# GpSimd folds the two sum-of-squares tiles into one, and TensorE reduces that one tile after the up product

## The chip, the cores and the metric

The kernel runs on one core of a Trainium2 chip. The metric is the device time of one execution in microseconds (us). TensorE is written PE in the profile (PEld is its weight load), VectorE is DVE, ScalarE is ACT, GpSimd is POOL and SyncE is SP.

## What is computed

One transformer-like block over x of shape 2 x 4096 x 512. The first half (layer norm, a gated linear recurrence, a residual add) is not touched by the change. The second half is a feed-forward part with ternary weights, and an RMS norm over the 2048 hidden values stands between its two products:

```python
def rms_norm(x):
    eps = jnp.finfo(x.dtype).eps.astype(jnp.float32)
    xf = x.astype(jnp.float32)
    inv = jax.lax.rsqrt(jnp.mean(xf * xf, axis=-1, keepdims=True) + eps)
    return (xf * inv).astype(x.dtype)
...
gate, up = jnp.split(gu, 2, axis=-1)
h = jax.nn.silu(gate) * up
hn = rms_norm(h)
...
h = _layernorm(x, axis=-1) * (1 + cb) + sb
x = x + gb * _L0_ffn_ref(h, L0_ffn_w_gate_up, L0_ffn_w_proj)
```

## The kernel before

The 8192 tokens are worked through in 16 chunks of 512 (256 of each batch), as a software pipeline. Iteration `i` runs the feed-forward part of chunk `c = i`, the recurrence of chunk `i + 1` and the first product of chunk `i + 2`. Iterations 1 to 13 are passes of a hardware loop; -2, -1, 0, 14, 15 and 16 are written out. Within an iteration `hm` counts the 16 tiles of 128 hidden channels. Each engine has its own instruction list in the order in which `iteration` is written for that engine, and semaphores (`sg[...]`) order the engines against each other.

For each `hm` TensorE makes the gate product into PSUM bank `PG` and the up product into bank `PU` (`gate_up`, L448), and then the down projection of an earlier tile into the four banks `Y` (`proj`, L458). ScalarE applies silu (L689), VectorE multiplies (L1076, `hidden`), ScalarE takes the high part and the square (L696, L699), and VectorE takes the low part (L1081).

The RMS factor is applied after the projection, so it is not needed until then. The squares of two neighbouring `hm` tiles are added by a DMA of GpSimd's queue (L1230, `add_squares`) into `ssum`, which holds two tiles of 128 x 512 f32: one for even `hm`, one for odd. (`ssum` is a part of the tile `hid`, and the profile's rows call it `hid`.) `ssum` of a chunk is whole when its last DMA, for `hm` 14 and 15, has landed, in the first `hm` steps of the next iteration.

At `hm == 1` of the next iteration TensorE sums `ssum` over the partitions (`ssq`, L471): for each 128 tokens one matmul per tile with a column of ones, eight f32 matmuls with one moving column, which the profile counts as 16 instructions. `ssq` waits for `sum_done`, and stands between the gate and the up product of `hm` 1. VectorE then scales the sums (L1086, `rms_factor`), GpSimd takes the power -0.5 (L1244, `root`), VectorE polishes it (L759 to L764) and multiplies the four banks `Y` by it (L1099, `finish`), which frees them (`y_free`) for the first projection of the new chunk, at `hm` 2. GpSimd then adds the result to the output by two DMAs (L1251). In iteration 16 only the last two projections and this reduction are left.

Of the kernel before, what the change touches and what calls it, by code (L numbers as in the profile page):

```python
# [21 lines left out]
P = 128  # L22
# [20 lines left out]
def adaln_block(nc, x, a_real, a_imag, W_in, b_in, Wg_x, bg_x, Wg_a, bg_a, W_out, b_out,  # L43
# [3 lines left out]
    ALU, ACT, AX = mybir.AluOpType, mybir.ActivationFunctionType, mybir.AxisListType  # L47
# [3 lines left out]
    with ctx:  # L51
        def sb(name, shape, dt):
            return ctx.enter_context(nc.sbuf_tensor(name, shape, dt))

        def pb(name, dt=f32):
            return ctx.enter_context(nc.psum_tensor(name, [P, 2048 // (4 if dt == f32 else 2)], dt))

        def sem(name):
# [41 lines left out]
        s, ssum = hid[:, 0, :], hid[:, 1:3, :]  # L100
        hb = sb("hb", [P, 2, TOK], f32)
        hr = sb("hr", [P, 4, 2, TOK], f32r)
        ones = sb("ones", [P, 1], f32)
# [34 lines left out]
        PX = [pb("PX0"), pb("PX1")]  # L138
# [18 lines left out]
            "z2_ready", "t2_done", "t2_free", "h2_hi", "h2_lo", "ln1", "ln2",  # L157

            "gate_done", "silu_done", "up_done", "hid_ready", "hid_hi", "hid_sq", "hid_lo", "sum_done",
            "proj_done", "ticked", "ssq_done", "rms", "y_free", "out_added", "x1_stored",  # L160
            "ln1_root", "ln2_root", "rms_root")}


        SUMS = 16 * (HM // 2)
# [5 lines left out]
        def i_is(i, n):  # L170
            return isinstance(i, int) and i == n
# [34 lines left out]
        def rows(t, c, b):  # L206
            return t[b, bass.ds(c * SEQ, SEQ), :].rearrange("(j p) d -> p j d", p=P)
# [98 lines left out]
        def _(pe):  # L306
            mm = nc.tensor.matmul
# [51 lines left out]
            def iteration(i, f, a2, a1, prev):  # L359
                c, a, b = i, i + 1, i + 2  # L360
# [99 lines left out]
                    last.then_inc(sg["proj_done"], 1)  # L460

                def ssq():
                    pe.wait_ge(sg["sum_done"], SUMS * c)

                    if i_is(i, CHUNKS):
                        pe.wait_ge(sg["rms"], RMS * (CHUNKS - 2) + 1)
                    else:
                        pe.wait_ge(sg["t2_free"], KD * (i + 1))
                    for j in range(NT):
                        for n in range(2):  # L470
                            last = mm(PX[0][:, j:j + 1], ssum[:, n, j * P:(j + 1) * P], ones[:, :],  # L471
                                      start=n == 0, stop=n == 1)
                    last.then_inc(sg["ssq_done"], 1)

                for hm in range(HM):
                    if i_is(i, -2):
                        for n in range(6):
                            if hm == MOD_SLOT[n]:
                                modulation(n)
                    h = prep_of(i, hm, QUANTISE)  # L480
                    if h is not None and not a2:
                        prep(h)
                    if a2 and hm == 12:
                        w_out(2)
                        w_out(3)
                    if a2 and hm == 15:
                        t2(0)
                        t2(1)
                    if f:
                        gate_up(hm, 0)  # L490
                    if prev and hm == 1:
                        ssq()
                    if a1 and hm == 12:
                        t1(0)
                        t1(1)
                    if a1 and hm == 13:
                        w_in(0)
                        w_in(1)
                    if a1 and hm == 14:
                        gates(0)  # L500
                        gates(1)
                    if a2 and hm == 15:
                        t2(2)
                        t2(3)
                    if f:
                        gate_up(hm, 1)
                    if a2 and hm == 11:
                        w_out(0)
                        w_out(1)
                    if a1 and hm == 12:  # L510
                        t1(2)
                        t1(3)
                    if a1 and hm == 13:
                        w_in(2)
                        w_in(3)
                    if a1 and hm == 14:
                        gates(2)
                        gates(3)
                    if h is not None and a2:
                        prep(h)  # L520
                    if hm >= 2 and f:
                        proj(c, hm - 2, not prev)
                    if hm < 2 and prev:
                        proj(c - 1, HM - 2 + hm, False)
# [672 lines left out]
        @block.gpsimd  # L1197
        def _(pool):
            G = nc.gpsimd
            for m in (ident, identb, tick):  # L1200
                G.memset(m[:, :], 0.0).then_inc(sg["ident_zeroed"], 1)
            pool.wait_ge(sg["ident_zeroed"], 3)
            for m in (ident, identb):
                G.affine_select(out=m[:, :], in_=m[:, :], compare_op=ALU.not_equal, fill=1.0, base=0,
                                pattern=[[-1, P]], channel_multiplier=1).then_inc(sg["ident_made"], 1)

            def prep(h):

                p = h % 2
                sign = q_s[p].rearrange("p (n g) -> p n g", g=GROUP)  # L1210
                pool.wait_ge(sg["raw_sign"], h + 1)
                pool.wait_ge(sg["scale_made"], h + 1)
                G.tensor_tensor(sign, sign, q_sc[:, p, :].unsqueeze(2).to_broadcast([P, NQ, GROUP]), ALU.mult)\
                 .then_inc(sg["signed_made"], 1)

            def iteration(i, f, a2, a1, prev):
                c, a, b = i, i + 1, i + 2

                def add_squares(hm):
                    pool.wait_ge(sg["hid_sq"], HM * c + hm + 1)  # L1220
                    if hm > 1:
                        pool.wait_ge(sg["sum_done"], SUMS * c + 16 * (hm // 2))
                    elif prev:
                        pool.wait_ge(sg["ssq_done"], c)
                    if hm > 1 or prev:
                        pool.wait_ge(sg["ticked"], HM // 2 * c + hm // 2)
                    G.tensor_tensor(tick[:, :], tick[:, :], tick[:, :], ALU.add).then_inc(sg["ticked"], 1)  # L1227
                    pair = sqr[:, hm % 4 - 1:hm % 4 + 1, :]
                    if hm > 1:
                        G.dma_start(ssum, pair, accum_op=ALU.add).then_inc(sg["sum_done"], 16)  # L1230
                    else:
                        G.dma_start(ssum, pair).then_inc(sg["sum_done"], 16)

                def residual(j):
                    if j == 0:
                        pool.wait_ge(sg["x_again"], 16 * B * (a + 1))
                    pool.wait_ge(sg["y_ready"], NT * a + j + 1)
                    G.tensor_tensor(x1n[:, j, :], x1n[:, j, :], yb[:, j % 2, :], ALU.add).then_inc(sg["x1_ready"], 1)  # L1238

                def root(name, which, step, n):  # L1240
                    if i_is(i, -2):
                        pool.wait_ge(sg["zeroed"], 5)
                    pool.wait_ge(sg[name], n)
                    G.tensor_tensor(nw[:, which, 1, :], nw[:, which, 0, :], mhalf[:, :], ALU.pow)\  # L1244
                     .then_inc(sg[name + "_root"], 1)

                def finish(b):
                    pool.wait_ge(sg["y_free"], NT * (c - 1) + JB * (b + 1))
                    if b == 0:
                        pool.wait_ge(sg["x1_stored"], 16 * B * c)  # L1250
                    G.dma_start(rows(out, i - 1, b), (yb, ev)[b][:, :, :], accum_op=ALU.add)\  # L1251
                     .then_inc(sg["out_added"], 16)

                for hm in range(HM):
                    h = prep_of(i, hm, SCALE)
                    if h is not None:
                        prep(h)
                    if prev and hm == 1:
                        root("rms", 2, c - 1, RMS * (c - 1) + 1)
                        for bb in range(B):  # L1260
                            finish(bb)
                    if a1 and hm == 11:
                        root("ln1", 0, b, LN * b + NT + 7)
                    if a2 and hm == 13:
                        root("ln2", 1, a, LN * a + NT + 7)
                    if a2:
                        if hm == 12:
                            for j in range(NT):
                                residual(j)
                    if f and hm % 2:  # L1270
                        add_squares(hm)
            iterations(pool, iteration)


# [21 lines left out]
```

## Time and profile before

| | us |
|---|---|
| median of three runs (2092.3 to 2094.31) | 2093.62 |
| the profiled execution | 2096.37 |
| its span in the trace | 2094.7 |
| PE busy in the span | 1936.3 (92%) |
| DVE busy | 1555.8 (74%) |
| ACT busy | 1118.8 (53%) |
| POOL busy | 404.3 (19%) |

The time of an execution is its span and what lies around it, here 1.67 us. Busy times are averages over a start of some 270 us, which prepares weights, over the loop, whose passes take 115.1 us each, and over an end. A busy PE is not PE at its peak.

### The profile page before, as it was taken

Reading aid. Unit: us, or ns where it says so; the run is one execution under the profiler, and the core shown is the slowest. Engines: PE = TensorE matmul, PEld = TensorE weight load, DVE = VectorE, ACT = ScalarE, POOL = GpSimd, SP = SyncE. Lnnn points to the kernel's source line nnn. Section 1 sums busy time; section 2 is a strip of 40 time slices with the busy share of each in tenths; the row PEclk is TensorE's granted clock in tenths of the full one; section 3 lists DMA queues with packets and bytes.
Section 4 is the critical chain, followed back from the end, with each engine's and each line's share of the span. In section 5 each row is a group of like instructions: output and inputs, shape, how many; then the busy total and the mean of one; then the engine's idle time right before and its main releaser. Section 6 shows DMA issues by size and latency. Waiting matters only on the chain.

```text
span 2094.7 us, 27246 instructions
## 1 busy us (share of the span) xinstructions
PE 1936.3 (92%) x9186; PEld 1087.6 (52%) x9186; DVE 1555.8 (74%) x2448; ACT 1118.8 (53%) x1754; POOL 404.3 (19%) x425
## 2 busy tenths in 40 slices
PE   6551689999999999999999999999999999999996
PEld 4421245555555555555555555555555555555554
DVE  6859886877869696868778696968777786968532
ACT  5564564637374655646373746555473637454431
POOL 3322312111212111121112121111212121111211
PEclk9665799999999999999999999999999999999998
DMA  6421022323223232323232233323242332323232
GB/s 204 155 66 30 31 71 60 92 61 90 60 70 70 84 66 70 80 59 91 60 90 60 70 70 87 63 70 80 52 98 60 81 65 74 70 60 71 61 71 51
DMA packets 74345, 155.84 MB, mean 74 GB/s; under 512 B 8770, under 2 KB 16962, under 8 KB 74307
## 3 DMA queue, kind: packets, MB, share of 16 engines
q0 software_dynamic: 27136, 83.90, 21.0%
q1 hardware_dynamic: 47170, 71.46, 9.9%
q8 instruction: 21, 0.34, 0.1%
q14 instruction: 18, 0.14, 0.0%
HBM read 54.67 MB, written 33.55 MB: 42 GB/s over the span
## 4 chain that ended last, share of the span: by engine, by line
PE 80%; ACT 6%; DVE 2%; issue 2%; DMA 1%; ACTq 0%; POOL 0%; POOLq 0%; DVEq 0%
PE Y L458 21%; PE PG L448 20%; PE PU L448 20%; PE PX L313 9%; PE PX L390 7%; ACT ev L581 3%; PE PX L471 1%; ACT ra L623 1%; PE PX L364 1%; DMA hid<-sqr 1%; ACT rb L625 1%; DVE rfg L1022 0%; ACT hr L696 0%; ACT sqr L699 0%; DVE small L869 0%
## 5 line engine op out<-in xcount | busy, mean ns | idle before, releaser
L458 PE MATMUL Y<-wpr,hr 128*128 128x512 f32 x2048 | 566.4, 419 | 0.0
L448 PE MATMUL PG<-h,wgu 128*128 128x512 f16 x2048 | 491.9, 381 | 3.3 <-DVE h L935 2.5
L448 PE MATMUL PU<-h,wgu 128*128 128x512 f16 x2048 | 486.4, 380 | 0.1
L458 PEld LDWEIGHTS Y<-wpr,hr 128*128 128x128 f32 x2048 | 385.9, 189 | 104.2 <-issue 0.3
L689 ACT ACTIVATE hid<-PG 128x512 f32<-128x512 f32 x256 | 152.0, 594 | 414.4 <-PE PG L448 414.2
L696 ACT ACTIVATE hr<-hb 128x512 fp32r<-128x512 f32 x256 | 160.9, 629 | 346.4 <-DVE hb L1076 346.1
L1076 DVE SCALAR_TENSOR_TENSOR hb<-PU,hid 128x512 f32<-128x512 f32 x256 | 176.0, 688 | 198.3 <-PE PU L448 198.2
L448 PEld LDWEIGHTS PU<-h,wgu 128*128 128x128 bf16 x2048 | 201.1, 99 | 233.9 <-issue 3.5
L448 PEld LDWEIGHTS PG<-h,wgu 128*128 128x128 bf16 x2048 | 179.8, 98 | 257.9 <-issue 61.4
L1227 POOL TENSOR_TENSOR tick<-tick 128x1 f32<-128x1 f32 x128 | 65.0, 508 | 941.8 <-ACT sqr L699 838.7
L1081 DVE TENSOR_TENSOR hr<-hb,hr 128x512 fp32r<-128x512 f32 x256 | 174.0, 680 | 47.2 <-ACT hr L696 47.2
L313 PE MATMUL PX<-wout,xs 128*128 128x512 f16 x768 | 175.4, 386 | 14.3 <-DVE yb L1063 7.6
L390 PE MATMUL PX<-rfg,win 128*128 128x512 f16 x768 | 172.2, 381 | 0.6 <-DVE rfg L925 0.6
L699 ACT ACTIVATE sqr<-hb 128x512 f32<-128x512 f32 x256 | 157.2, 614 | 0.0
L1244 POOL TENSOR_TENSOR nw<-nw,mhalf 128x4 f32<-128x4 f32 x48 | 55.7, 1159 | 416.4 <-DVE nw L913 276.0
L313 PEld LDWEIGHTS PX<-wout,xs 128*128 128x128 f16 x768 | 74.9, 99 | 108.9 <-issue 9.8
L390 PEld LDWEIGHTS PX<-rfg,win 128*128 128x128 f16 x768 | 75.5, 99 | 91.9 <-issue 1.7
L355 PE MATMUL Y<-identb,h 128*128 128x128 bf16 x192 | 36.1, 282 | 91.2 <-DVE hid L886 90.3
L974 DVE RECIPROCAL rc<-rc 128x256 f32<-128x256 f32 x64 | 109.3, 1729 | 0.0
L930 DVE SCALAR_TENSOR_TENSOR xs<-xri,xs 128x512 f16<-128x512 f32 x64 | 44.1, 692 | 87.5 <-ACT xs L615 87.5
L581 ACT ACTIVATE ev<-PX,mod_shift,mod_scale 128x256 f32<-128x256 f32 x192 | 95.5, 558 | 17.3 <-PE PX L364 16.3
L1238 POOL TENSOR_TENSOR x1n<-x1n,yb 128x512 f32<-128x512 f32 x64 | 81.2, 1269 | 105.9 <-DVE yb L1066 105.9
(164 smaller groups left out, 2407.5 us busy)
## 6 DMA issues: line engine op xcount, KB each, us to landing
hid<-sqr POOLq DMA_DIRECT2D x128, 512.0 KB, 4.5
z<-in_L_attn_x_dram SPq DMA_DIRECT2D x32, 512.0 KB, 4.0
x1n<-in_L_attn_x_dram SPq DMA_DIRECT2D x32, 512.0 KB, 4.1
out_dram<-x1n SPq DMA_DIRECT2D x32, 512.0 KB, 2.8
sqr<-in_L_ffn_w_gate_up_dram SPq DMA_DIRECT2D x32, 256.0 KB, 3.7
out_dram<-yb POOLq DMA_DIRECT2D x16, 512.0 KB, 5.6
out_dram<-ev POOLq DMA_DIRECT2D x16, 512.0 KB, 7.5
sqr<-in_L_ffn_w_proj_dram SPq DMA_DIRECT2D x16, 256.0 KB, 3.3
```

Of the source, the lines that this page charges most:

```text
L313: last = mm(dst, lhs(a, k), rhs(b, k), start=n == 0, stop=n == len(todo) - 1)
L390: last = mm(PX[m % 2][:, :], win[:, p, k, m * P:(m + 1) * P], h1[:, q, k, :], start=k == n == 0, stop=k == KD - 1 and n == 2)
L448: last = mm(bank[:, :], wgu[:, k, up * H + hm * P:up * H + (hm + 1) * P], h2[:, p, k, :], start=k == p == 0, stop=k == KD - 1 and p == 1)
L458: last = mm(Y[j][:, :], hr[:, hm % 4, p, j * P:(j + 1) * P], wpr[:, hm, :], start=hm == p == 0, stop=hm == HM - 1 and p == 1)
L581: last = A(dst[:, cols(bb)], PX[k % 2][:, cols(bb)], ACT.Identity, scale=mod_scale[:, n, k, bb:bb + 1], bias=mod_shift[:, n, k, bb:bb + 1])
L689: A(s[:, :], PG[:, :], ACT.Silu, scale=1.0 / XS).then_inc(sg["silu_done"], 1)
L696: A(hr[:, hm % 4, 0, :], hb[:, hm % 2, :], ACT.Copy).then_inc(sg["hid_hi"], 1)
L699: A(sqr[:, hm % 4, :], hb[:, hm % 2, :], ACT.Square).then_inc(sg["hid_sq"], 1)
L974: V.reciprocal(rc[:, g, cols(bb)], rc[:, g, cols(bb)]).then_inc(sg["inv_ready"], 1)
L1076: V.scalar_tensor_tensor(hb[:, hm % 2, :], PU[:, :], 1.0 / XS, s[:, :], ALU.mult, ALU.mult)\
L1081: V.tensor_tensor(hr[:, hm % 4, 1, :], hb[:, hm % 2, :], hr[:, hm % 4, 0, :], ALU.subtract)\
L1238: G.tensor_tensor(x1n[:, j, :], x1n[:, j, :], yb[:, j % 2, :], ALU.add).then_inc(sg["x1_ready"], 1)
```

## The change

GpSimd gets a new instruction: at `hm == 1`, ahead of `root`, it waits for `sum_done` and adds the two tiles of `ssum` into the first. TensorE's `ssq` waits for that add (`sum_whole`) in place of `sum_done`, does four matmuls on the one tile in place of eight on two, and stands behind the up product of `hm` 1 in place of ahead of it.

```diff
                 def ssq():
-                    pe.wait_ge(sg["sum_done"], SUMS * c)
+                    pe.wait_ge(sg["sum_whole"], c)
...
                     for j in range(NT):
-                        for n in range(2):
-                            last = mm(PX[0][:, j:j + 1], ssum[:, n, j * P:(j + 1) * P], ones[:, :],
-                                      start=n == 0, stop=n == 1)
+                        last = mm(PX[0][:, j:j + 1], ssum[:, 0, j * P:(j + 1) * P], ones[:, :], start=True, stop=True)
                     last.then_inc(sg["ssq_done"], 1)
...
                     if f:
                         gate_up(hm, 0)
-                    if prev and hm == 1:
-                        ssq()
...
                     if f:
                         gate_up(hm, 1)
+                    if prev and hm == 1:
+                        ssq()
...
+                def add_halves():
+                    pool.wait_ge(sg["sum_done"], SUMS * c)
+                    G.tensor_tensor(ssum[:, 0, :], ssum[:, 0, :], ssum[:, 1, :], ALU.add).then_inc(sg["sum_whole"], 1)
+
...
                     if prev and hm == 1:
+                        add_halves()
                         root("rms", 2, c - 1, RMS * (c - 1) + 1)
```

On TensorE, in iteration 14 (the loop's passes are alike), the rows around `hm` 1 read as follows; `PX` is the bank of the sums, `PG` and `PU` are gate and up, `Y` is the projection.

```order
@@ -572,6 +571,6 @@
 L458 MATMUL Y<-wpr,hr 128x512 x8
 L448 MATMUL PG<-h,wgu 128x512 x8
-L471 MATMUL PX<-ones,hid 128x1 x8
-L448 MATMUL PU<-h,wgu 128x512 x8
+L448 MATMUL PU<-h,wgu 128x512 x8
+L470 MATMUL PX<-ones,hid 128x1 x4
 L458 MATMUL Y<-wpr,hr 128x512 x8
 L448 MATMUL PG<-h,wgu 128x512 x8
```

The sums move from between the two products to between the up product and the projection, and are half as many.

On GpSimd, at the start of a loop pass, these rows stood before, with the semaphores that each waits for:

```order
L199 ISA
L1244 TENSOR_TENSOR nw<-nw,mhalf 128x4 [waits rms]
L1248 ISA
L1250 REGISTER_ALU [waits y_free]
L1251 ISA [waits x1_stored]
L1251 DMA out_dram<-yb 128x2x512
```

and these stand there after the change:

```order
L199 ISA
L1234 TENSOR_TENSOR hid<-hid 128x512 [waits sum_done]
L1245 ISA
L1246 TENSOR_TENSOR nw<-nw,mhalf 128x4 [waits rms]
L1250 ISA
L1252 REGISTER_ALU [waits y_free]
```

The add of the two tiles is the first thing on GpSimd's list in a pass, ahead of the root, and the wait for `sum_done` has moved to it from TensorE.

At the end of the program, in iteration 16, TensorE's rows are these; nothing but the last projection follows the sums.

```order
@@ -670,5 +669,5 @@
 L448 MATMUL PU<-h,wgu 128x512 x8
 L458 MATMUL Y<-wpr,hr 128x512 x16
-L471 MATMUL PX<-ones,hid 128x1 x8
+L470 MATMUL PX<-ones,hid 128x1 x4
 L458 MATMUL Y<-wpr,hr 128x512 x8
 L51 UNCONDITIONAL_BRANCH
```

Here the sums are halved in place, since there is no up product to go behind.

## Rows read from the trace of the kernel before

**Rows 1.** The page: busy times over the span, and shares of the chain that ended last.
```profile
PE 1936.3 (92%) x9186; PEld 1087.6 (52%) x9186; DVE 1555.8 (74%) x2448; ACT 1118.8 (53%) x1754; POOL 404.3 (19%) x425
...
PE 80%; ACT 6%; DVE 2%; issue 2%; DMA 1%; ACTq 0%; POOL 0%; POOLq 0%; DVEq 0%
```

**Rows 2.** The chain in order of time, first loop pass: start us, us, piece.
```profile
388.99 1.74 PE PG L448 x8
390.73 1.68 PE PX L471 x16
392.41 1.75 PE PU L448 x8
```

**Rows 3.** Groups by line, weight loads: busy us, mean ns of one | idle before.
```profile
L458 PEld LDWEIGHTS Y<-wpr,hr 128*128 128x128 f32 x2048 | 385.9, 189 | 104.2 <-issue 0.3
...
L448 PEld LDWEIGHTS PU<-h,wgu 128*128 128x128 bf16 x2048 | 201.1, 99 | 233.9 <-issue 3.5
```

**Rows 4.** The view of line L1230, the adding DMA, from issue to landing.
```profile
DMA to landing us min/median/max: 4.5/4.5/5.7
```

**Rows 5.** Timeline, first loop pass: start us, us, what [idle before <-releaser].
```profile
385.33 0.85 POOL L1230 DMA_DIRECT2D hid<-sqr  x1
...
387.94 2.43 DVE L964 TENSOR_TENSOR_SCAN ph<-rfg 128x256 f32<-128x256 f32 x4
...
390.40 0.69 DVE L967 TENSOR_SCALAR rfg<-ph 128x1024 f32<-128x1024 f32 x1
...
391.01 1.22 DVE L979 SCALAR_TENSOR_TENSOR ra<-ra,rd 128x1024 f32<-128x1024 f32 x1
...
392.15 0.68 DVE L1081 TENSOR_TENSOR hr<-hb,hr 128x512 fp32r<-128x512 f32 x1
...
392.51 0.60 ACT L689 ACTIVATE hid<-PG 128x512 f32<-128x512 f32 x1
...
394.19 0.69 DVE L1076 SCALAR_TENSOR_TENSOR hb<-PU,hid 128x512 f32<-128x512 f32 x1 [1.36 <-PE PU L448]
...
395.04 1.03 POOL L1244 TENSOR_TENSOR nw<-nw,mhalf 128x4 f32<-128x4 f32 x1 [8.86 <-DVE nw L1086]
...
398.57 1.40 DVE L1099 SCALAR_TENSOR_TENSOR ev<-Y,nw,gb_row 128x512 f32<-128x512 f32 x2
...
399.14 2.21 PE L458 MATMUL Y<-wpr,hr 128*128 128x512 f32 x8
```

**Rows 6.** Timeline of DVE and POOL, later in the same pass.
```profile
426.78 2.67 DVE L1022 TENSOR_TENSOR_SCAN rfg<-rc,carry,ra 128x256 f32<-128x256 f32 x4
...
428.29 0.50 POOL L1227 TENSOR_TENSOR tick<-tick 128x1 f32<-128x1 f32 x1 [8.98 <-ACT sqr L699]
...
454.71 1.27 POOL L1238 TENSOR_TENSOR x1n<-x1n,yb 128x512 f32<-128x512 f32 x1 [3.64 <-DVE yb L1066]
455.26 1.27 DVE L1066 TENSOR_TENSOR yb<-yb,ga_row 128x512 f32<-128x512 f32 x1
```

**Rows 7.** Timeline of iteration 14, where the last adding DMA landed late.
```profile
1889.23 1.22 DVE L979 SCALAR_TENSOR_TENSOR ra<-ra,rd 128x1024 f32<-128x1024 f32 x1
...
1889.64 1.95 PE L471 MATMUL PX<-ones,hid 128*128 128x1 f32 x16 [0.52 <-DMA hid<-sqr]
```

**Rows 8.** Tenth loop pass: timeline; windows (busy by engine, then PEclk, DMA, GB/s).
```profile
1426.89 1.94 PE L471 MATMUL PX<-ones,hid 128*128 128x1 f32 x16 [0.48 <-DMA hid<-sqr]
...
1428.69 3.34 PE L448 MATMUL PU<-h,wgu 128*128 128x512 f16 x8
...
1428.50:1434.00 5.50, 5.50 (x20) 3.07 (x21) 1.93 (x3) 1.42 (x3) 1.03 (x1) 0.69 0.00 0
```

**Rows 9.** The chain in order of time, the program's end.
```profile
2069.49 4.49 DMA hid<-sqr
...
2074.02 3.54 PE PX L471 x16
2077.56 3.58 PE Y L458 x8
```

More of the change, by code:

```diff
@@ L159, in adaln_block @@
             "gate_done", "silu_done", "up_done", "hid_ready", "hid_hi", "hid_sq", "hid_lo", "sum_done",
-            "proj_done", "ticked", "ssq_done", "rms", "y_free", "out_added", "x1_stored",
+            "proj_done", "ticked", "sum_whole", "ssq_done", "rms", "y_free", "out_added", "x1_stored",
             "ln1_root", "ln2_root", "rms_root")}
```

## The prediction

> **What bounds the kernel now.** I read the page first, for who is busy and who is on the chain. PE is busy 92% of the span and carries 80% of the chain that ended last; DVE carries 2% and POOL none [rows 1]. So time taken off PE's list is time off the kernel, as long as no other engine is late in that stretch. The chain in order of time shows the stretch: in a loop pass the gate product, the sums and the up product of `hm` 1 follow each other on the chain without a gap, and the sums take 1.68 us of it [rows 2]. There are fifteen such passes (iterations 1 to 15), and a sixteenth set of sums at the program's end, which is different: there PE has nothing left but one projection, the chain runs through the adding DMA (4.49 us), and the sums take 3.54 us [rows 9]. So I work out the two places apart, and the timeline of the first pass tells whether VectorE and GpSimd can follow.
>
> **The halved sums.** Four matmuls in place of eight. The sixteen instructions took 1.68 us of the chain, 0.105 us each, and differ in nothing but their addresses, so eight take 0.84 us and 0.84 us is freed in each pass: 15 x 0.84 = 12.6 us. I subtract something for the place. The first weight load behind one-column matmuls has no long matmul to lie beside. Before, that was a load for the up product, 99 ns; now it is one for the projection, 189 ns [rows 3]. The trace of before has this neighbourhood only at the end, at the low clock, so I bound it: nothing, if the load is hidden after all, and 0.2 us, if a whole load is exposed. I take the difference of the two loads, 0.09 us, or 1.4 us over fifteen passes.
>
> **The add, and whether TensorE waits for it.** In the first pass the last adding DMA is issued at 385.33 [rows 5] and lands 4.5 us later [rows 4], at 389.83. An add of two 128 x 512 f32 tiles on GpSimd took 1.27 us [rows 6]. GpSimd has nothing else to do: it sat idle 8.86 us before the root at 395.04 [rows 5]. Unhindered, the add would end at 391.1. The sums used to start at 390.73 on the chain; behind the up product (1.75 us) they start at 392.48 [rows 2]. That leaves 1.4 us.
>
> Part of it goes to VectorE. The add of one element in each partition waited at 428.29 for 0.50 us, until 428.79; VectorE's four scans from 426.78 take 0.67 us each, so that is where the third ended [rows 6]. The reverse stands there too: with GpSimd's add running from 454.71 to 455.98, VectorE's multiply from 455.26, which elsewhere takes 0.68 (the 128 x 512 subtraction at 392.15 [rows 5]), took 1.27 [rows 6]. So GpSimd waits for the VectorE instruction that is running, gets in at its end, and then holds VectorE up. At 389.83 VectorE is in the last of four scans, which end at 390.37. The add then runs from 390.37 to 391.64, still 0.8 us ahead of the sums. I take no wait on TensorE in a common pass; the bounds are nothing and, if it has to let the two instructions at 390.40 and 391.01 pass as well (until 392.23), 392.23 + 1.27 - 392.48 = 1.0 us.
>
> In two passes the DMA landed late and TensorE waited 0.52 us (iteration 14 [rows 7]) and 0.48 us (the tenth [rows 8]). There the add meets the instruction at 1889.23, which ends at 1890.45; the add ends at 1891.72, while the sums would be due at 1889.64 - 0.52 + 1.75 = 1890.87. That is a wait of 0.85 us in place of 0.52. I take 0.35 us more in each of two passes: 0.7 us.
>
> **What the add does to VectorE.** While GpSimd holds it up, VectorE falls back, by between 0.58 us (the stretch of the row at 455.26) and 1.27 us (the whole add) [rows 6]. In the first pass it has 1.36 us of idle time ahead of the multiply at 394.19, in which it waits for the up product [rows 5]. That product now comes earlier by the whole 1.68 us, but the multiply also needs the silu that ends at 393.11 [rows 5]. So the list of VectorE from 394.19 on stays where it was in the worst of the two cases (0.09 us earlier), and moves 0.78 earlier in the best.
>
> What is late next, if VectorE is late, is the freeing of the banks: the last of the four multiplications of `finish` ends at 399.97, and the projection whose first matmul starts at 399.14 reaches the fourth bank three quarters into its 2.21 us, at 400.80 [rows 5]. On TensorE this moves 0.84 - 0.09 = 0.75 earlier, to 400.05. With VectorE's list only 0.09 earlier the bank is free at 399.88, so the margin is 0.17 us. I take no wait.
>
> A rule bears on that margin. The Trainium skill's "SBUF — State Buffer", section "SBUF: two separate sides", says that VectorE and GpSimd share a port pair as an exclusive lock which whoever starts first keeps for its whole instruction. The stretch from 0.68 to 1.27 us above agrees with that. By the rule VectorE loses the whole add and the margin at the fourth bank is the small one; by the stretched row alone it would be 0.7 us wider. The sum of the forecast is the same by both.
>
> **The end of the program.** Nothing covers the add here, and VectorE is idle. The add costs 1.27 us, and half of the sums' 3.54 us [rows 9] saves 1.77 us: 0.5 us gained. If the wake of GpSimd and then of TensorE takes 0.1 us each, it is 0.3. I take 0.4; bounds are a loss of 0.4 (if the sums, now behind a longer pause, cost as much for each as before and the add 1.27 plus 0.9 of start) and a gain of 0.5. The last projection stays behind the sums on TensorE and is on the chain in either case.
>
> **The sum.** 12.6 - 1.4 - 0.7 + 0.4 = 10.9 us. Against the profiled execution's 2096.37 us that is 2085.5 us, and against the median of the runs (2093.62, which is 2.75 us below the profiled one) 2082.7 us, 0.52% less. A measurement of this kernel tells about 0.2%, 4.2 us, from no change.
>
> **Rivals.**
>
> *VectorE pays more than its idle time.* If each instruction that is held up costs more than the add itself, or the scans and the two instructions behind them are held up in turn, VectorE is behind by 1.36 us plus something, the banks come late, and TensorE waits at the first projection of the chunk in every pass for all but 0.08 us of that something (399.97 against 400.05). For it speaks that the margin is thin; against it, that one add can lie across one boundary only, and that at 455.26 VectorE lost 0.58 us where the overlap was 0.72. With 0.35 us of waiting in each of fifteen passes 5.3 us are lost: a gain of 5.6 us, 2088.0. With 0.6 us it is a gain of 1.9 us, no change.
>
> *The gain is lost elsewhere.* PE's 0.84 us could come back at the next place where it waits for ScalarE. The chain has 6% on ACT [rows 1]. Against it: these waits begin behind PE's own products of the same pass, so they move with it. That would be 2093.
>
> *TensorE waits for the add: slower.* GpSimd gets in only when VectorE's list runs dry. In the first pass that list is unbroken from 387.94 until 392.83, the end of the subtraction at 392.15 [rows 5]. The add would then end at 394.10, and the sums start 1.6 us late, in the fourteen passes in which VectorE has the recurrence to do. This is 0.75 gained and 1.6 lost, 0.85 a pass: 14 x 0.85 = 11.9 us slower, 2105.5. It decides from the point at which the add ends after 392.48 + 0.75 = 393.23, so if it starts 2.1 us or more after the landing. What speaks against it is the small add that got in between two scans with more of VectorE's list ready behind [rows 6]. It has an aggravation: in the tenth pass, after a wait of 0.48 us and sixteen one-column matmuls, the up product took 3.34 us, and the granted clock of the stretch was 0.69 [rows 8], a mix of the low level, 1.2 GHz, and the full 2.4 GHz. In iteration 14 a wait of 0.52 us had the same instructions behind it, and the sums took 1.95 us as there [rows 7]. The up product normally holds the chain for 1.75 us, so each such fall costs some 1.5 us. The Trainium skill's "TensorE: Matmul & The Clock Gate", Part 1, has the clock throttled by default and released by activity. By that rule waits at the sums would bring more falls, and the slower time would be higher still; the two passes with a wait do not settle it.
>
> **How the numbers follow.** The forecast, a gain of 7.5 to 13.5 us, gets 0.66 (12.6 + 0.5 = 13.1 with nothing exposed and no wait; 12.6 - 3.0 - 1.5 - 0.7 + 0.4 = 7.8 with 0.2 us exposed and a wait of 0.1 us a pass); that is 2080.1 to 2086.1. VectorE paying more (a gain of 2 to 7.5) gets 0.17, of which about a third lies within 0.2%. Lost elsewhere 0.05, waiting for the add 0.09, and a gain above 13.5 us 0.03. So faster by over 0.2%: 0.66 + 0.11 + 0.03 = 0.80; within 0.2%: 0.06 + 0.05 = 0.11; slower 0.09. For 8 in 10 I take from 2079 to 2090: it leaves out the slower case, the lost gain, and the thin ends.
>
> **What would show it.** In the changed profile the chain should show eight instructions of the sums for about 0.84 us in a pass, right between up and projection, with PE not waiting for POOL; the matmul group of the sums half as large; the add at 1.3 to 1.9 us, ending about 0.8 us before the sums; VectorE's scan or clamp (L964, L967) stretched, and its idle time before the multiply of `hm` 1 shrunk; the distance of two passes down from 115.1 to about 114.3 us. A wait of PE on `sum_whole` in common passes, a wait for `y_free` at the projection of `hm` 2, or a low granted clock behind the sums would make the prediction wrong, as would sums that take more than half of 1.68 us by much.

## The result and the profile after

The changed kernel took 2082.73 us (median of 6 runs, 2080.68 to 2083.08) against 2093.68 us before (6 runs, 2092.30 to 2094.31): a ratio of 0.9946, 95% interval 0.9933 to 0.9959, so 10.95 us less. In a second comparison on another chip it was 2081.32 against 2095.57 us, 0.9934 (0.9920 to 0.9948). The profiled execution after took 2082.97 us.

The first lines of the page after: the span, busy times, and the shares of the chain that ended last.

```profile
span 2081.3 us, 27006 instructions
...
PE 1920.1 (92%) x9058; PEld 1073.4 (52%) x9058; DVE 1568.3 (75%) x2448; ACT 1118.5 (54%) x1754; POOL 427.3 (21%) x441
...
PE 80%; ACT 6%; issue 2%; DVE 2%; POOL 0%; DMA 0%; ACTq 0%; POOLq 0%; DVEq 0%
```

Against [rows 1] PE has 128 instructions and 16.2 us less, GpSimd has 16 instructions and 23 us more, and VectorE, whose list is the same, is busy 12.5 us longer. The shares of the chain are nearly as they were: GpSimd got work, and apart from the tenth pass and the program's end, shown below, its add is not on the chain.

The chain in order of time in the first loop pass (start us, us, piece), to set beside [rows 2]:

```profile
388.28 1.74 PE PG L448 x8
390.02 1.73 PE PU L448 x8
391.75 0.79 PE PX L470 x8
392.54 1.98 PE Y L458 x8
```

The sums stand between up and projection and hold the chain for 0.79 us in place of 1.68. The projection behind them holds it for 1.98; the one of the step before (386.41), with no sums in front, for 1.87.

The timeline of that pass (start us, us, what, idle before and its releaser), to set beside [rows 5]:

```profile
387.24 2.43 DVE L962 TENSOR_TENSOR_SCAN ph<-rfg 128x256 f32<-128x256 f32 x4
...
389.21 1.52 POOL L1234 TENSOR_TENSOR hid<-hid 128x512 f32<-128x512 f32 x1 [3.74 <-DMA hid<-sqr]
389.70 1.58 DVE L965 TENSOR_SCALAR rfg<-ph 128x1024 f32<-128x1024 f32 x1
391.20 1.21 DVE L977 SCALAR_TENSOR_TENSOR ra<-ra,rd 128x1024 f32<-128x1024 f32 x1
391.59 0.95 PE L470 MATMUL PX<-ones,hid 128*128 128x1 f32 x8
...
392.94 0.68 DVE L1074 SCALAR_TENSOR_TENSOR hb<-PU,hid 128x512 f32<-128x512 f32 x1
...
397.30 1.40 DVE L1097 SCALAR_TENSOR_TENSOR ev<-Y,nw,gb_row 128x512 f32<-128x512 f32 x2
397.63 2.21 PE L458 MATMUL Y<-wpr,hr 128*128 128x512 f32 x8
```

The add becomes ready at 389.21, during the last of the four scans, and ends at 390.73, 0.86 us ahead of the sums, so TensorE has no wait for it. VectorE pays: its clamp took 0.69 us before [rows 5] and takes 1.58 here, 0.89 more. Its idle time ahead of the multiply of `hm` 1 (L1074), 1.36 us in [rows 5], is gone, and the multiply still stands earlier: 4.82 us after the start of the gate product (388.12) in place of 5.36, counted from the gate product's 388.83 before. The last bank is free at 397.30 + 1.40 = 398.70, and the projection reaches it at 397.63 + 0.75 x 2.21 = 399.29, so 0.59 us lie between.

From sums to sums a common pass takes 114.27 us in place of 115.08: 0.81 us less. Two passes differ from the common ones. The tenth, with its windows (busy by engine, then PEclk, DMA, GB/s), to set beside [rows 8]:

```profile
1414.30 0.86 POOL L1228 DMA_DIRECT2D hid<-sqr  x1 [1.19 <-issue]
...
1418.72 1.22 DVE L977 SCALAR_TENSOR_TENSOR ra<-ra,rd 128x1024 f32<-128x1024 f32 x1
1418.89 2.16 POOL L1234 TENSOR_TENSOR hid<-hid 128x512 f32<-128x512 f32 x1 [3.74 <-DMA hid<-sqr]
...
1421.19 1.05 PE L470 MATMUL PX<-ones,hid 128*128 128x1 f32 x8 [1.01 <-POOL hid L1234]
1422.10 3.23 PE L458 MATMUL Y<-wpr,hr 128*128 128x512 f32 x8
```

```profile
1419.00:1424.00 5.00, 3.99 (x20) 2.77 (x19) 4.93 (x5) 2.97 (x4) 3.09 (x2) 0.87 0.00 0
1424.00:1428.00 4.00, 4.00 (x15) 1.77 (x14) 2.97 (x9) 0.43 (x1) 0.29 (x1) 0.73 0.00 0
```

Here the last adding DMA is issued 1.19 us late. GpSimd becomes ready 0.17 us after VectorE's L977 has begun, lets it pass (until 1419.94) and ends at 1421.05. TensorE waits 1.01 us, in place of 0.48, and the granted clock behind it falls below 1.00, to a mix of the 1.2 and the 2.4 GHz level, as it did before. The pass and the next are 2.84 us longer than common ones; before it was 2.40.

Iteration 14, to set beside [rows 7], went the other way:

```profile
1878.35 1.35 POOL L1234 TENSOR_TENSOR hid<-hid 128x512 f32<-128x512 f32 x1 [4.37 <-DMA hid<-sqr]
1878.49 2.29 DVE L977 SCALAR_TENSOR_TENSOR ra<-ra,rd 128x1024 f32<-128x1024 f32 x1
...
1879.94 0.95 PE L470 MATMUL PX<-ones,hid 128*128 128x1 f32 x8
```

The add stands 0.14 us ahead of the same VectorE instruction. Now that one is held (2.29 in place of 1.22), the add is through at 1879.70, and the sums do not wait.

The end of the program, from the chain, to set beside [rows 9]:

```profile
2056.34 4.49 DMA hid<-sqr
...
2060.90 1.26 POOL hid L1234
...
2062.21 1.86 PE PX L470 x8
2064.07 3.64 PE Y L458 x8
```

The sums cost 1.86 in place of 3.54 us and the add 1.26. From the issue of that DMA to the end of the span there are 24.96 us in place of 25.21.

So the two profiled spans, 13.4 us apart, are made up as follows: fifteen passes at 0.81 are 12.15; the tenth gives back 0.44; iteration 14 lost 0.8 before and nothing now; the end gives 0.25. That is 12.75. The remaining 0.7 us lie ahead of the first loop pass, where the change has nothing: its gate product for `hm` 1 starts at 388.12 us in place of 388.83. In the second trace of the same changed kernel (e8) it starts at 389.31, so this stretch differs by 1.2 us between executions of one kernel.

### The profile page after: what moved, and what is told of

The parts are those of the page before. It is cut to its first block, busy times and chain, and to the rows that moved or that the text cites. A ratio compares the mean times of both kernels' runs of the same rounds, so it can differ in the third digit from the quotient of the medians.

```text
span 2081.3 us, 27006 instructions
## 1 busy us (share of the span) xinstructions
PE 1920.1 (92%) x9058; PEld 1073.4 (52%) x9058; DVE 1568.3 (75%) x2448; ACT 1118.5 (54%) x1754; POOL 427.3 (21%) x441
## 4 chain that ended last, share of the span: by engine, by line
PE 80%; ACT 6%; issue 2%; DVE 2%; POOL 0%; DMA 0%; ACTq 0%; POOLq 0%; DVEq 0%
PE Y L458 22%; PE PG L448 20%; PE PU L448 20%; PE PX L313 9%; PE PX L390 7%; ACT ev L579 3%; ACT ra L621 1%; PE PX L364 1%; PE PX L470 1%; ACT rb L623 1%; DVE rfg L1020 0%; ACT hr L694 0%; DMA hid<-sqr 0%; ACT sqr L697 0%; POOL hid L1234 0%
## 5 line engine op out<-in xcount | busy, mean ns | idle before, releaser
L1074 DVE SCALAR_TENSOR_TENSOR hb<-PU,hid 128x512 f32<-128x512 f32 x256 | 176.1, 688 | 172.4 <-PE PU L448 171.3
```

Source lines behind the costliest of these rows:

```text
L1074: V.scalar_tensor_tensor(hb[:, hm % 2, :], PU[:, :], 1.0 / XS, s[:, :], ALU.mult, ALU.mult)\
```

## The experiments

The first four ran beside 18 runs of the kernel before (2094.35 us), the other four beside 10 (2095.57). Pass lengths are from the start of one set of sums to the next, in common loop passes; "tenth" is what the two intervals around the tenth sums have over common ones. The edit of e1 is shown against the kernel before, that of e6 against e4, that of e7 against e6, the others against the changed kernel.

| kernel | us (runs) | ratio, 95% | pass | tenth |
|---|---|---|---|---|
| before | see above | | 115.08 | 2.40 |
| e1: move only | 2094.15 (11) | 0.9995, 0.9986 to 1.0004 | 115.17 | 0 |
| e2: add, not moved | 2100.89 (8) | 1.0028, 1.0017 to 1.0038 | 115.26 | 3.57 |
| e3: one half, no add | 2078.18 (5) | 0.9919, 0.9905 to 0.9932 | 114.28 | 0 |
| e4: VectorE adds | 2079.85 (5) | 0.9930, 0.9916 to 0.9943 | 114.27 | 0 |
| e5: a second add | 2088.98 (6) | 0.9969, 0.9957 to 0.9981 | 114.74 | 0.79 |
| e6: one-pass sums | 2068.92 (4) | 0.9874, 0.9859 to 0.9889 | 113.62 | 0.1 |
| e7: e6, end reordered | 2067.56 (4) | 0.9866, 0.9851 to 0.9881 | 113.63 | 0.1 |
| e8: the change again | 2081.32 (5) | 0.9934, 0.9920 to 0.9948 | 114.28 | 1.26 |

**e1, the move alone**, with all eight matmuls and the old wait:

```diff
-                    if prev and hm == 1:
-                        ssq()
...
                     if f:
                         gate_up(hm, 1)
+                    if prev and hm == 1:
+                        ssq()
```

> Only the move: the eight matmuls of the sums stand behind the up product, with no add. Theory (the time comes from the eight instructions that are gone, and the move only covers the add): 2092 to 2094.5 us against 2093.7 of before, since 1.68 us of sums are still on the chain in each pass and only the two waits of about 0.5 us for a late transfer go. Rival (the time comes from the place, off the way of the up product): 2083 to 2086 us.

As expected: no difference that the runs show. The chain of the first pass:

```profile
390.90 1.73 PE PU L448 x8
392.63 1.68 PE PX L471 x16
394.31 1.97 PE Y L458 x8
```

The sums cost the same 1.68 us in their new place, the projection behind them 1.97 in place of 1.87, and the pass is 0.09 us longer than before. That is the size and the place of the prediction's exposed weight load; the load itself was not varied. The step from e1 to the change (115.17 to 114.27) is then what the halving is worth: 0.90 us. The late DMA of the tenth pass is there too, and no pass waits for it: the up product covers it. In this one trace that makes 2.5 us less than before from the first pass's gate product to the end; the medians are 0.2 us apart, and the interval (2.9 us less to 0.8 more) does not decide between the two.

**e2, the add without the move**: `ssq` stands ahead of the up product again.

```diff
                         gate_up(hm, 0)
+                    if prev and hm == 1:
+                        ssq()
...
                         gate_up(hm, 1)
-                    if prev and hm == 1:
-                        ssq()
```

> Only the add: four matmuls on the folded tile, but ahead of the up product as before. Theory: the add ends about 2.6 us after the start of the gate product, the sums are due 1.7 us after it, so PE waits 0.9 us in each of fifteen passes, which uses up the 0.8 us gained there: 2093 to 2097 us. Rival (a wait there also lets the granted clock fall, at some 1.5 us each time, as in the tenth pass of before): 2110 us or more if it falls in every pass.

Slower than expected by some 4 us, and slower than before. The second pass of e2, and the sums of its tenth:

```profile
506.53 1.90 PE L448 MATMUL PG<-h,wgu 128*128 128x512 f16 x8
509.25 1.05 PE L470 MATMUL PX<-ones,hid 128*128 128x1 f32 x8 [0.82 <-POOL hid L1234]
510.15 1.89 PE L448 MATMUL PU<-h,wgu 128*128 128x512 f16 x8
...
1433.29 1.05 PE L470 MATMUL PX<-ones,hid 128*128 128x1 f32 x8 [2.73 <-POOL hid L1234]
```

the second pass of the kernel before:

```profile
503.92 1.90 PE L448 MATMUL PG<-h,wgu 128*128 128x512 f16 x8
505.65 1.84 PE L471 MATMUL PX<-ones,hid 128*128 128x1 f32 x16
507.36 1.89 PE L448 MATMUL PU<-h,wgu 128*128 128x512 f16 x8
```

and two windows of e2, one around the second pass's sums and one behind the tenth's:

```profile
500.00:515.00 15.00, 14.18 (x67) 7.80 (x66) 12.22 (x20) 11.87 (x17) 3.58 (x4) 1.00 0.31 82
1434.00:1438.00 4.00, 4.00 (x13) 2.15 (x14) 0.55 (x1) 0.00 (x0) 0.00 (x0) 0.57 0.00 0
```

TensorE waits 0.81 to 0.83 us in every common pass, and the clock stays at 1.00 there. It falls behind the wait of 2.73 us, to 0.57, and behind one of 1.37 us in iteration 14 (0.72 from 1897 to 1901 us). So a fall does not come with every wait of 0.8 us.

The pass is 0.18 us longer than before, and the rows show why the wait costs more than its 0.82 us. From the start of the gate product to that of the sums there are 2.72 us in place of 1.73: 0.99 more. The wait is counted from the end of the gate product as the profile models it, and without a wait the sums start 0.17 us ahead of that end. From the start of the sums to the up product there are 0.90 us in place of 1.71: 0.81 less. That is a little under the 0.89 of sums that did not wait (1.68 less 0.79): behind a wait their group takes 1.05 in place of 0.95, which I read as its first load lying bare. 0.99 less 0.81 is 0.18.

From the first pass's gate product to the end of the span e2 takes 1710.9 us and the kernel before 1705.9. These 5.0 us are most of the 6.5 between the medians; the rest is open.

**e3, the sums of one half without any add.** It leaves the odd tiles' squares out.

```diff
-                    pe.wait_ge(sg["sum_whole"], c)
+                    pe.wait_ge(sg["sum_done"], SUMS * c)
...
-                        add_halves()
```

> The changed kernel without the add on GpSimd: the four matmuls sum only one of the two tiles, so half of the squares is left out. Theory (the add is covered in the passes, and what VectorE loses by it comes out of its idle time): 2081 to 2082.5 us against 2082.7 of the changed kernel, from 1.3 us at the program's end and about 0.5 us in a late pass. Rival (the hold on VectorE costs something in every pass): 0.2 us or more a pass less, 2079.5 us or below.

Faster than expected, by the rival's number and not by its mechanism: the pass is 114.28 us, as in the change, so holding VectorE up costs a common pass nothing. The gain lies in the tenth pass, which no longer waits though its DMA is late there too, and at the end (timeline of the tenth pass; chain of the end):

```profile
1415.55 0.86 POOL L1228 DMA_DIRECT2D hid<-sqr  x1 [1.19 <-issue]
...
1421.27 0.95 PE L470 MATMUL PX<-ones,hid 128*128 128x1 f32 x8
```

```profile
2054.81 4.49 DMA hid<-sqr
...
2059.34 1.87 PE PX L470 x8
```

From the 15th to the 16th sums it takes 82.35 us, the change 83.69: 1.34 us, the whole add. With the tenth pass's 1.3 to 2.8 us that is 2.6 to 4.2 us; by the ratios to the kernel before, e3 and the change are 3.1 us (second comparison) to 5.7 us (first) apart.

**e4, the same add on VectorE**, at `hm` 0, behind the clamp.

```diff
+                def add_halves():
+                    dve.wait_ge(sg["sum_done"], SUMS * c)
+                    V.tensor_tensor(ssum[:, 0, :], ssum[:, 0, :], ssum[:, 1, :], ALU.add).then_inc(sg["sum_whole"], 1)
...
                         if hm == 0:
+                            if prev:
+                                add_halves()
                             root_gain()
...
-                        add_halves()
```

> The add stands on VectorE, between the clamp of the phase and the gain of hm 0, in place of GpSimd; all else as in the changed kernel. Theory: it takes about 0.69 us out of VectorE's idle time, TensorE does not wait, and 0.6 us is gained at the program's end: 2081.5 to 2083 us. Rival (VectorE's list is at its limit, so 0.69 us more on it comes back at the banks of the first projection): 2086 us or more.

Faster than expected by 1.7 us, and the rival's wait at the banks did not come. The tenth pass and, apart, the chain of the end:

```profile
1419.23 0.69 DVE L1084 TENSOR_TENSOR hid<-hid 128x512 f32<-128x512 f32 x1
...
1420.41 0.95 PE L470 MATMUL PX<-ones,hid 128*128 128x1 f32 x8
```

```profile
2058.40 0.70 DVE hid L1084
```

On VectorE the add takes 0.69 us, less than the 0.89 that VectorE lost to GpSimd's add, and it need not get in anywhere: no pass waits, common passes are 114.27 as with GpSimd, and the end is 0.61 us shorter (83.08 against 83.69). From the first pass's gate product to the end of the span e4 takes 1689.7 us, and the change 1693.2 and 1691.9 in its two traces, so the traces put VectorE's add 2.2 to 3.5 us ahead. The ratios (0.9930 against 0.9946 and 0.9934) do not separate them: the intervals overlap. The Trainium skill's "GPSIMD Engine Reference", section "4.1 Engine selection", gives elementwise work on a tile to VectorE, since GpSimd takes about twice as long with two inputs. The trace agrees: 0.69 against 1.26 us.

**e5, a second add of the same size on GpSimd**, on a tile that is free then, right behind the first.

```diff
+                    G.tensor_tensor(spare, spare, spare, ALU.add).then_inc(sg["spare_added"], 1)
...
+                        pool.wait_ge(sg["spare_added"], c)
```

> The changed kernel with a second, equal add on GpSimd right behind the first, on a spare tile that nobody reads: VectorE is held up twice, and TensorE's wait is for the first add alone. Theory (what VectorE loses first comes out of a margin; in the changed trace the last bank is free at 398.70 and TensorE reaches it at 399.29, a margin of 0.59 us): a second hold of about 1.25 us goes beyond it by 0.65 us in each of fourteen passes, so the pass grows from 114.27 to about 114.9 us and the time to 2088 to 2094 us. Rival (VectorE has idle time left, and the hold costs nothing however long): a pass of 114.3 us and 2082 to 2084 us.

The first pass:

```profile
391.39 2.06 DVE L979 SCALAR_TENSOR_TENSOR ra<-ra,rd 128x1024 f32<-128x1024 f32 x1
...
398.47 0.30 PEld L460 LDWEIGHTS Y<-wpr,hr 128*128 128x128 f32 x2 [0.27 <-DVE yb L1099]
399.13 0.30 PEld L460 LDWEIGHTS Y<-wpr,hr 128*128 128x128 f32 x2 [0.36 <-DVE ev L1099]
...
399.79 0.30 PEld L460 LDWEIGHTS Y<-wpr,hr 128*128 128x128 f32 x2 [0.36 <-DVE ev L1099]
```

As expected in kind, at the low end of the range. The second add holds the next VectorE instruction (2.06 in place of 1.22, so 0.84 us). Now the wait of the prediction's first rival is there: the projection's weight loads wait for VectorE at the second, third and fourth bank. The pass is 0.47 us longer. A hold of 0.84 against a margin of 0.59 should have cost 0.25; so 0.37 us of the margin could be used. A load that waits at a bank delays its own matmul too, so that the projection no longer takes a quarter of 2.21 us for each bank; that is how I read the three rows, and it was not tried apart. With one load of 189 ns [rows 3] laid bare, 0.25 + 0.19 makes an estimate of 0.44. In the tenth pass TensorE is itself late by its wait, and the 0.47 is not paid there: 0.79 is the 1.26 of e8 less 0.47.

**e6, e4 with the folded tile written as f16** and a column of ones in f16, so that each matmul is one instruction. The sums of squares are rounded to 16 bits ahead of the reduction.

```diff
-                        last = mm(PX[0][:, j:j + 1], ssum[:, 0, j * P:(j + 1) * P], ones[:, :], start=True, stop=True)
+                        last = mm(PX[0][:, j:j + 1], sumh[:, j * P:(j + 1) * P], onesh[:, 0:1], start=True, stop=True)
...
-                    V.tensor_tensor(ssum[:, 0, :], ssum[:, 0, :], ssum[:, 1, :], ALU.add).then_inc(sg["sum_whole"], 1)
+                    V.tensor_tensor(sumh, ssum[:, 0, :], ssum[:, 1, :], ALU.add).then_inc(sg["sum_whole"], 1)
```

> VectorE adds, as in the run before, and writes the folded tile in 16 bits (f16), so each sum is one instruction on TensorE in place of two, four in all. Theory (each instruction of the sums costs about 0.105 us of the chain): 0.42 us less in fifteen passes and 0.4 us at the end, 2071.5 to 2075 us against 2079.85 of the kernel with the f32 tile. Rival (the place of the sums costs a fixed time, and the number of instructions no longer matters): 2077 us or more.

Faster than expected. The chain of the first pass:

```profile
392.31 0.08 PE PX L473 x4
```

and in the timeline, at the fourth bank of the next projection:

```profile
399.03 0.30 PEld L461 LDWEIGHTS Y<-wpr,hr 128*128 128x128 f32 x2 [0.23 <-DVE ev L1106]
```

Four f16 instructions hold the chain 0.08 us, 0.02 each, where f32 ones held it 0.10 each. The pass lost 0.65 us where the sums gave 0.71: TensorE has begun to wait for VectorE at the banks, by 0.23 us at a load. What the sums still hold at this place is 0.08 us, and behind it VectorE is late.

**e7, e6 with the sums of iteration 16 behind the last projection.**

```diff
-                    if prev and hm == 1:
+                    if prev and hm == 1 and not i_is(i, CHUNKS):
                         ssq()
...
+                    if i_is(i, CHUNKS) and hm == 1:
+                        ssq()
```

> As the run with the 16-bit tile, and in the last iteration the sums stand behind the last projection, which then runs while the adding transfer is under way. Theory (at the program's end the sums and the projection behind them lie on the chain, after the transfer): the projection's 3.6 us leave the chain and the root with its polish, about 2.1 us behind the sums, takes its place, 1 to 2 us less than the run with the 16-bit tile: 2070 to 2073.5 us. Rival (the end is set by the output's own transfers): no difference.

The first multiplication of the last `finish`, in e6 and then in e7:

```profile
2053.48 1.41 DVE L1106 SCALAR_TENSOR_TENSOR yb<-Y,nw,gb_row 128x512 f32<-128x512 f32 x2 [1.73 <-PE Y L461]
```

```profile
2052.80 1.41 DVE L1108 SCALAR_TENSOR_TENSOR yb<-Y,nw,gb_row 128x512 f32<-128x512 f32 x2
```

Faster still, and below the range that was expected. The sums start at 2049.49 in e6 and 2050.52 in e7, so `finish` follows them after 3.99 and 2.28 us: 1.71 us gained. The medians are 1.36 us apart; the intervals of their ratios overlap. It is the fastest kernel here, 28.0 us (1.34%) below before.

**e8, the change again**, for the tenth pass.

> The changed kernel itself, on the chip and beside the runs of before that the other kernels of this group have. Theory: 2081.5 to 2084 us, with passes of 114.27 us, and a wait for the add in the one pass whose transfer is issued late. Rival (the 3 us between it and the kernel in which VectorE adds are the chip's, not the kernel's): 2079 to 2081 us.

The time was 0.2 us below the range expected and 0.3 above the rival's, so it settles nothing between the two. The sums of the tenth pass, and a window from there on:

```profile
1422.47 1.05 PE L470 MATMUL PX<-ones,hid 128*128 128x1 f32 x8 [1.01 <-POOL hid L1234]
```

```profile
1424.00:1428.00 4.00, 4.00 (x20) 2.13 (x19) 3.79 (x9) 1.50 (x4) 0.83 (x1) 1.00 0.00 0
```

The wait is the same 1.01 us, and the clock does not fall: the two intervals are 1.26 us over common ones in place of 2.84. So the wait costs 1.26 (by e2's rows, 1.01 and the 0.17 and 0.1 around it, which make 1.28), and the fall, when it comes, 1.6 more.

## Why the prediction came out, and where it did not

**The halved sums: right, sized a little low.** Predicted 0.84 less 0.09 of exposed load, 0.75 a pass. Measured 0.90 (e1 to the change) less 0.09 (e1 to before), 0.81 a pass. The exposed load came out to the hundredth of a microsecond. The even price of 0.105 us an instruction held for f32 (0.79 for eight, 0.10 each) but not for f16 in e6.

**The add in a common pass: right.** It gets in at the end of a VectorE instruction while more of VectorE's list is ready, ends 0.86 us ahead of the sums (predicted 0.8), and TensorE does not wait. The slower rival needed GpSimd to wait until VectorE's list runs dry; the rows of the first pass show the add going in between the scans and the clamp. The prediction read this from one row, the small add at 428.29 [rows 6]. Others in that trace agree: the one at 417.64 ends at 418.53, 0.06 us behind the end of the VectorE instruction L998, with the next of VectorE's list already started at 418.39. Not all do: the one at 401.40 ends at 402.18, in the middle of a reciprocal (L974).

**What VectorE pays: right in kind.** It lost 0.89 us, between the 0.58 and 1.27 named; the multiply of `hm` 1 came 0.54 us earlier, between 0.09 and 0.78. The Trainium skill's "SBUF — State Buffer", section "SBUF: two separate sides", has the shared pair kept by whoever starts first for its whole instruction. The tenth pass and iteration 14 show both orders of it: 0.17 us behind L977 the add waits for it, 0.14 us ahead of L977 the add holds it for 1.07 us.

**The margin at the fourth bank: mis-sized.** Predicted 0.17 us, with VectorE losing the whole add of 1.27; the profile has 0.59, and most of the difference is that VectorE lost 0.89, 0.38 less. In e5 0.37 of it could be used. The place was right: with a second add the banks are what VectorE is late for, and the first rival's wait appears.

**The two late passes: wrong.** The term was 0.35 us lost in each, 0.7 in all. The tenth waited 1.01 us (predicted 0.85) and lost 0.44 more than before; iteration 14 did not wait at all and gained 0.8. What failed is "there the add meets the instruction at 1889.23": which of the two comes first was decided by less than 0.2 us, and I fixed it from one row for both. The term came to about +0.35 us. The clock, on which no number of the forecast rested, is the larger unknown there, 1.6 us in one execution and nothing in another. Of the signs that the prediction named against itself, a low granted clock behind the sums did appear, in this one pass, as it had before the change.

**The end: 0.25 us gained, predicted 0.4.** The sums were halved (1.86 of 3.54), the add took 1.26; the wakes and a projection that took 3.64 in place of 3.58 took the rest.

**The sum.** Predicted 10.9, measured 10.95 between the first medians and 14.25 between the second. The terms that the traces show add up to 12.75. With e8's trace, in which the clock does not fall, the time from the first pass's gate product to the end is 14.0 us shorter than before, against 12.7 in the first trace. So part of what lies between the two comparisons can be the clock; the rest is open. That the forecast of 2082.7 us was hit so closely is luck: the passes and the late ones were put 2 us too low together.

## What to carry to other kernels

An add that halves one-column matmuls is paid for on the engine that does it and on the one that it holds up; look how long that second engine may be late, and at which wait, before asking what the add itself takes. A move that gains nothing by itself (e1) can be what makes another edit gain: here it supplied the 1.7 us that cover the add, and the same add without it made the kernel slower (e2). When a reduction over the partitions is on the chain, look first at the type of its operands: going to 16 bits was worth 0.65 us a pass here, nearly as much as the halving, where the rounding can be allowed. And try the fold on the engine that has to wait for no other: here VectorE's add took 0.69 us, less than what it lost to GpSimd's.

## What the runs showed that I had not expected

- The last adding DMA of the tenth loop pass is issued 1.19 us late in the trace of the kernel before and in those of the change and all eight experiments, with no wait that the profile shows. Why in that pass alone was not tried and is open.
- The granted clock after a wait at the sums: no fall after 0.81 us in the common passes of e2, none after 1.01 in e8 and e5, a fall after 1.01 in the change, and in the kernel before one after 0.48 [rows 8] and none after the 0.52 of iteration 14 (1.00 from 1887 to 1895 us). The Trainium skill's "TensorE: Matmul & The Clock Gate", Part 1, ties the clock to the engine's recent activity; these rows show that the length of the one wait does not settle it, and what does is open.
- Four one-column f16 matmuls, each with its own 128 x 128 weights, hold the chain for 0.08 us in all.
